# Reordering the instruction lists of a fused attention and expert kernel: ramp, border and last pair

## The edit

In stage 1 ScalarE first copies one element, so that its activation table is loaded before any data is there. The low parts of blocks 2 and 3 of x, which GpSimd made, are shared: GpSimd takes one half, VectorE the other. On ScalarE the four `base` tiles, the copy of W2's high part and `high_weights(0)` leave the block loop; `high_weights(0)` comes behind the last fold copy, pieces 1 to 3 go to stage 2. VectorE makes the key sums right after its block loop and no weight pieces in stage 1; GpSimd makes pieces 0 and 7, VectorE 1 to 6 within stage 2. The strings of the first stage-2 block are reordered. At the border, each early score product waits only for the last reader of its own bank. In the last pair GpSimd takes the output steps 0, 2, 4 instead of 1, 3, 5, and steps 6 and 7 change tiles.

```diff
@@ sync
             for n in range(E):
                 if n == RAW:
                     sp.wait_ge(lo_ready.sem, lo_ready.at(NB - 3))
+                    sp.wait_ge(lo_near.sem, lo_near.at(NB - 1))
@@ gpsimd, stage 1
             def split_low(b):
-                for half in range(2):
-                    pool.wait_ge(hi_ready.sem, hi_ready.at(b, half + 1))
-                    pool.tensor_tensor(xT_lo[:, b % 2, half, :], ...)
+                pool.wait_ge(hi_ready.sem, hi_ready.at(b, 1))
+                pool.tensor_tensor(share(xT_lo[:, b % 2, :, :], b, 0), ...)
@@ vector, stage 1
                 for bank in range(2):
                     features(b, bank)
                 if b + 2 < NB:
+                    split_near(b + 2, 1)
                     moments(b + 2)
...
-                if b == 2:
-                    (w2_lo)
+            (w2_lo)
+            dve.wait_ge(kv_read.sem, kv_read.at(NB - 1))
+            (kscol, kv, kshead)
             (scaled_sim, sn)
-            for n in range(WEIGHTS_EARLY):
-                low_weights(n)
-            dve.wait_ge(kv_read.sem, kv_read.at(NB - 1))
-            (kscol, kv, kshead)
-            low_weights(WEIGHTS_EARLY)
@@ scalar, stage 1
+            act.wait_ge(ones_set, 1)
+            act.activation(touched[:, :], ones[:, 0:1], ACT.Copy)
             split_high(0)
             split_high(1)
             for b in range(NB):
                 for bank in range(2):
                     scaled_queries(b, bank)
-                if b in (1, 2):
-                    for tile in range(2 * b - 2, 2 * b):
-                        base(tile)
-                if b == NB - 1:
-                    fold_copy(1)
-                    high_weights(0)
                 for bank in range(2):
                     exps(b, bank)
...
                 if b == 2:
                     fold_copy(0)
-                    (w2_hi)
+            fold_copy(1)
+            (w2_hi)
             act.wait_ge(feat_turned, 1)
             act.activation(featT, featT_bank, ACT.Copy).then_inc(featT_copied, 1)
-            for n in range(1, RAW):
-                high_weights(n)
+            for tile in range(FIRST):
+                base(tile)
             fold_copy(2)
+            high_weights(0)
             for half in range(2):
                 act.wait_ge(gw_done, half + 1)
@@ stage 2, first block
-PE_START = """... hidden+1:1 message+1 h2_transpose mlp+1:0 gate expert:0 expert:1 mlp+1:1 expert:2 ...
+PE_START = """... hidden+1:1 message+1 mlp+1:0 h2_transpose mlp+1:1 gate expert:0 expert:1 expert:2 ...
-DVE_START = """low_weights+3 den+1:0 den+1:1 den+1:2 hidden_low:0 hidden_low:1 stats:0:0 stats:0:1 aggr:0 ...
+DVE_START = """den+1:0 den+1:1 den+1:2 hidden_low:0 hidden_low:1 stats:0:0 stats:0:1 aggr:0 centre_message:0
+    centre_message:1 f_low+1 low_weights+1 stats:1:0 ... router:6 low_weights+2 f_low+2 combine:2 ...
-ACT_START = """hidden_high:0 hidden_high:1 high_weights+4 f_high+1 scale_message base+2 ...
+ACT_START = """high_weights+1 hidden_high:0 hidden_high:1 high_weights+2 f_high+1 high_weights+3 scale_message base+1 ...
-POOL_START = """residual residual+1 ksum_product+1 scale_features+1 ksum_product+2 rstds:0 ...
+POOL_START = """low_weights ksum_product+1 residual scale_features+1 ksum_product+2 rstds:0 ...
@@ stage 3
+        def step(p, r):
+            odd = r % 2 if p < PAIRS - 1 or r < STEPS - 2 else 1 - r % 2
+            return 2 * p + odd, r // 2
-    BY_POOL = (1, 3, 5)
+    BY_POOL = [(1, 3, 5)] * (PAIRS - 1) + [(0, 2, 4)]
-                if k == 0:
-                    pe.wait_ge(second["exp_done"].sem, second["exp_done"].at(second["early_chunks"] - 1))
+                if k < 4:
+                    pe.wait_ge(second["exp_done"].sem, second["exp_done"].at(second["last_in_bank"](k)))
```

More of the change, by code:

```diff
@@ L34 @@
 PAIR_TILES = 2
-WEIGHTS_EARLY = 2
+LOW_BY_POOL = (0, 7)
 PAIR = PAIR_TILES * P
@@ L123, in stage1 @@
     ident, ones = t["ident"], t["ones"]
-    w_raw, raw, raw_in, w_high, w_split = t["w_raw"], t["raw"], t["raw_in"], t["w_high"], t["w_split"]
+    w_raw, raw, raw_in, w_high = t["w_raw"], t["raw"], t["raw_in"], t["w_high"]
     rstd, grow, shift = t["rstd"], t["grow"], t["shift"]
@@ L146, in stage1 @@
         w2_raw = c.sb("w2_raw", [P, 4, C])
+        touched = c.sb("touched", [P, 1])
         wq_raw = w_raw[:, RAW - 1, 0:2 * C].rearrange("p (h n) -> p h n", h=2)
@@ L199, in stage1 @@
         hi_ready = c.flag("hi_ready", 2)
-        lo_near = c.flag("lo_near", 2)
-        lo_ready = c.flag("lo_ready", 2)
+        lo_near = Tally(c.sem("lo_near"), [2, 2, 1, 1])
+        lo_ready = c.flag("lo_ready", 1)
         q_done = c.flag("q_done", 2)
@@ L212, in stage1 @@
         ks_copied = c.sem("ks_copied")
-        kv_masked = c.sem("kv_masked")
         kv_turned = c.sem("kv_turned")
@@ L337, in split_low @@
             def split_low(b):
-                for half in range(2):
-                    pool.wait_ge(hi_ready.sem, hi_ready.at(b, half + 1))
-                    pool.tensor_tensor(xT_lo[:, b % 2, half, :], xT(b)[:, half, :], xT_hi[:, b % 2, half, :].bitcast(F32),
-                                       ALU.subtract).then_inc(lo_ready.sem, 1)
+                pool.wait_ge(hi_ready.sem, hi_ready.at(b, 1))
+                pool.tensor_tensor(share(xT_lo[:, b % 2, :, :], b, 0), share(xT(b), b, 0), share(xT_hi[:, b % 2, :, :], b, 0).bitcast(F32),
+                                   ALU.subtract).then_inc(lo_ready.sem, 1)
             row_scales(0)
@@ L350, in gpsimd @@
             row_scales(3)
+            base_scales(2)
+            base_scales(3)
             pool.wait_ge(gate_dve, 1)
@@ L356, in gpsimd @@
             pool.tensor_tensor(simn[:, 2, :], simn[:, 0, :], t["minus_one"][:, 0:E], ALU.pow).then_inc(gate_pool, 1)
+            pool.wait_ge(ks_steps, 1)
+            for half in range(2):
+                pool.tensor_scalar(ksdiag[:, half, :], ident[:, :], kscol[:, half:half + 1], None, ALU.mult).then_inc(ks_diag, 1)
             pool.wait_ge(gate_act, 1)
@@ L360, in gpsimd @@
             pool.tensor_tensor(t["sig"][:, :], gates[:, 0, :], t["minus_one"][:, 0:E], ALU.pow).then_inc(gate_pool, 1)
-            base_scales(2)
-            base_scales(3)
             pool.wait_ge(vec_in, 64)
             pool.tensor_tensor(t["b12"][:, :], b1b[:, :], b2b[:, :], ALU.add).then_inc(tables, 1)
-            pool.wait_ge(ks_steps, 1)
-            for half in range(2):
-                pool.tensor_scalar(ksdiag[:, half, :], ident[:, :], kscol[:, half:half + 1], None, ALU.mult).then_inc(ks_diag, 1)
         def vector(dve):
@@ L385, in split_near @@
                 dve.wait_ge(hi_ready.sem, hi_ready.at(b, k + 1))
-                dve.tensor_tensor(share(xT_lo[:, b, :, :], b, k), share(xT(b), b, k), share(xT_hi[:, b, :, :], b, k).bitcast(F32),
+                dve.tensor_tensor(share(xT_lo[:, b % 2, :, :], b, k), share(xT(b), b, k), share(xT_hi[:, b % 2, :, :], b, k).bitcast(F32),
                                   ALU.subtract).then_inc(lo_near.sem, 1)
@@ L430, in vector @@
                     dve.tensor_copy(simn[:, 0, :], misc[0][:, 0:E]).then_inc(gate_dve, 1)
-                if b == 2:
-                    dve.wait_ge(w2_split, 1)
-                    dve.tensor_tensor(t["w2_lo"][:, :, :], w2_raw[:, :, :], t["w2_hi"][:, :, :].bitcast(F32), ALU.subtract).then_inc(w2_split, 1)
+            dve.wait_ge(w2_split, 1)
+            dve.tensor_tensor(t["w2_lo"][:, :, :], w2_raw[:, :, :], t["w2_hi"][:, :, :].bitcast(F32), ALU.subtract).then_inc(w2_split, 1)
+            dve.wait_ge(kv_read.sem, kv_read.at(NB - 1))
+            dve.tensor_copy(kscol[:, :].unsqueeze(2), kvp[:, :, P:V1]).then_inc(ks_steps, 1)
+            dve.tensor_tensor(kv[:, :, :], kvp[:, :, 0:P], headmask[:, :].unsqueeze(1).to_broadcast([P, 2, P]),
+                              ALU.mult).then_inc(ks_steps, 1)
+            dve.wait_ge(ks_steps, 1)
+            dve.tensor_tensor(kshead[:, :, :], headsel[:, :].unsqueeze(1).to_broadcast([P, 2, HEADS // 2]),
+                              kscol[:, :].unsqueeze(2).to_broadcast([P, 2, HEADS // 2]), ALU.mult).then_inc(ks_steps, 1)
             dve.wait_ge(gate_pool, 3)
@@ L537, in scalar @@
                     fold_copy(0)
-                    act.wait_ge(w2_in, 16)
-                    act.activation(t["w2_hi"][:, :, :], w2_raw[:, :, :], ACT.Copy).then_inc(w2_split, 1)
+            fold_copy(1)
+            act.wait_ge(w2_in, 16)
+            act.activation(t["w2_hi"][:, :, :], w2_raw[:, :, :], ACT.Copy).then_inc(w2_split, 1)
             act.wait_ge(feat_turned, 1)
@@ L562, in project_q @@
                     if i % 2 == 0:
-                        pe.wait_ge(lo_near.sem, lo_near.at(min(b, 1), i // 2 + 1 if b == 0 else None))
+                        pe.wait_ge(lo_near.sem, lo_near.at(b, i // 2 + 1 if b == 0 else None))
                         pe.wait_ge(q_copied.sem, q_copied.at(b - 2, i + 2))
@@ L643, in tensor @@
             fold_weights(2)
```

(86 more changed lines are left out.)

13 lines of the change are left out of this document (1 added, 12 removed).

## The computation

```python
x  = layernorm(x)                       # x: (4, 2048, 256); eight heads of 32
q  = x @ Wq; f = elu(q) + 1             # f is both queries and keys, q / L the values
KV = sum_s f_s q_s ; Ksum = sum_s f_s   # over the whole sequence, per head
msg = (f KV / (f . Ksum)) @ Wm
x  = x0 + x + LN(msg) + LN(relu(msg @ W1) @ W2)
h  = layernorm(x)                       # router with sigmoid gates: mask and softmax over 8 experts
q, k, v = sum_e mask_e * (h @ W_e)      # 8 experts, each 256 x (128 + 128 + 128)
o  = causal_attention(q, k, v)          # one head of 128, sequences of 1024
x  = x + h + sum_e mask_e route_e * (o @ Wo_e)
```

## The kernel as it stood

| | |
|---|---|
| median of 3 runs | 329.77 us (327.51 to 329.86) |
| profiled execution, slowest core | 328.61 us, span 327.1 us (core 1) |
| spans of the eight cores | 324.1, 327.1, 323.0, 326.0, 324.4, 323.2, 325.3, 322.9 us |
| busy on core 1: PE, DVE, ACT, POOL | 89%, 72%, 37%, 50% |
| PE busy, 30 to 40 us | 4.68 us of 10 |
| granted clock of PE, 30 to 40 us, 40 to 50 us | 0.91, 0.74 |
| low part of a piece of x (`kT_lo`), POOL, 2 of 128x512 | 2.57 us |
| PE a_qp (q projection) waits for POOL kT_lo, two waits | 1.9 us |
| low part of a weight piece (`w_lo`), DVE | 1.08 us |
| last output sums: DVE x L1763 waits for POOL x L1672, three waits | 2.0 us, longest 0.9 |

### Its profile

The page is one execution under the profiler, slowest core; times in us unless marked ns, Lnnn a source line. Parts: engine busy times, 40 slices in busy tenths (PEclk is TensorE's granted clock), DMA queues, the critical chain, the costliest instruction groups (busy, mean ns, idle before and its releaser), DMA issues.

```text
span 327.1 us, 7284 instructions; the slowest of 8 cores (322.9 to 327.1 us)
## 1 busy us (share of the span) xinstructions
PE 289.6 (89%) x1970; PEld 271.9 (83%) x1970; DVE 235.4 (72%) x609; ACT 122.2 (37%) x281; POOL 164.1 (50%) x316
## 2 busy tenths in 40 slices
PE   8869299959984999999999999999999978999992
PEld 7757277959974999999899999999999957779871
DVE  1767078669867578778778778768786867787564
ACT  3378335532240223323313402420403257584441
POOL 3189543565569348458458446535503026353064
PEclk9999879979995999999999999999999999999998
DMA  5996913000000000000000000000000000000101
GB/s 166 289 249 99 302 64 130 3 0 0 4 1 2 0 3 0 3 1 0 2 3 0 4 1 0 2 3 0 2 1 3 0 2 2 0 32 3 35 1 63
DMA packets 5702, 12.06 MB, mean 37 GB/s; under 512 B 800, under 2 KB 2976, under 8 KB 5536
## 3 DMA queue, kind: packets, MB, share of 16 engines
q1 hardware_dynamic: 5664, 11.61, 12.3%
HBM read 10.56 MB, written 1.05 MB: 36 GB/s over the span
## 4 chain that ended last, share of the span: by engine, by line
PE 55%; DVE 12%; issue 12%; DMA 7%; SPq 4%; ACT 3%; POOL 3%; DVEq 1%; POOLq 0%; ACTq 0%
PE b_X L105 22%; PE b_F L105 13%; PE c_S L105 7%; DMA raw_early<-Wkvq 7%; PE c_Y L105 3%; DVE b_acc L1326 2%; PE c_T L1796 2%; PE c_T L105 2%; SPq L270 1%; DVE b_bn L1201 1%; PE a_kvp L579 1%; PE b_F L1406 1%; DVE x L1240 1%; PE b_F L1420 1%; SPq L267 1%
## 5 line engine op out<-in xcount | busy, mean ns | idle before, releaser
L105 PE MATMUL b_X<-w_lo,b_h2T_hi 128*128 128x384 f32 (+1 forms) x256 | 82.4, 322 | 3.1 <-DVE b_acc L1326 2.0
L105 PE MATMUL b_X<-w_hi,b_h2T_hi 128*128 128x384 f32 (+1 forms) x256 | 79.7, 312 | 0.0
L105 PE MATMUL b_X<-w_hi,b_h2T_lo 128*128 128x384 f32 (+1 forms) x256 | 79.6, 311 | 0.0
L1326 DVE SCALAR_TENSOR_TENSOR b_acc<-b_X,b_mask,b_acc 128x384 f32<-128x384 f32 x112 | 59.0, 543 | 19.5 <-PE b_X L105 14.3
L105 PEld LDWEIGHTS b_X<-w_lo,b_h2T_hi 128*128 128x128 f32 x256 | 48.9, 191 | 5.0 <-issue 4.5
L105 PEld LDWEIGHTS b_X<-w_hi,b_h2T_hi 128*128 128x128 f32 x256 | 48.8, 191 | 0.2
L105 PEld LDWEIGHTS b_X<-w_hi,b_h2T_lo 128*128 128x128 f32 x256 | 48.7, 190 | 0.0
L965 POOL TENSOR_SCALAR b_ve<-b_mv 128x2 f32<-128x2 f32 x24 | 5.9, 245 | 50.6 <-DVE b_mv L1210 50.0
L1672 POOL TENSOR_TENSOR x<-x,c_term 128x256 f32<-128x256 f32 x24 | 17.7, 736 | 26.2 <-ACT c_term L1712 23.9
L967 POOL TENSOR_TENSOR b_rstd<-b_ve,minus_half 128x2 f32<-128x2 f32 x24 | 17.8, 740 | 3.6
L1119 ACT ACTIVATE b_expo<-b_gated 128x16 f32<-128x16 f32 x8 | 1.7, 214 | 43.6 <-DVE b_gated L1305 43.6
(11 more groups left out here) (290 smaller groups left out, 861.0 us busy)
## 6 DMA issues: line engine op xcount, KB each, us to landing
x<-x_in SPq DMA_DIRECT2D x3, 512.0 KB, 10.9
raw_early<-Wkvq SPq DMA_DIRECT2D x4, 384.0 KB, 23.2
w_raw<-Wkvq SPq DMA_DIRECT2D x4, 384.0 KB, 14.5
w_raw<-xT_in SPq DMA_DIRECT2D x2, 512.0 KB, 10.4
wo_raw<-Wo SPq DMA_DIRECT2D x1, 1024.0 KB, 4.8
out<-x SPq DMA_DIRECT2D x4, 256.0 KB, 2.5
a_xT<-xT_in SPq DMA_DIRECT2D x2, 256.0 KB, 3.9
x<-x_in SPq DMA_DIRECT2D x2, 256.0 KB, 4.8
```

Source lines behind the costliest of these rows:

```text
L105: last = eng.matmul(out, a, b, start=(begin and i == 0), stop=(end and i == n - 1))
L1326: dve.scalar_tensor_tensor(out=acc[:, b % 2, i, 0:w], in0=X[k % 4][:, 0:w], scalar=mask[:, b % 2, i, e:e + 1], in1=acc[:, b % 2, i, 0:w], ...
```

## Measured

Change in run time: -1.4%.

The changed kernel takes 325.16 us (median of 4 runs) against 329.81 us beside it: a ratio of 0.9862, interval 0.983 to 0.9895, so 1.4% faster. On another chip it took 323.55 us against 328.98 us, 0.9846 (0.9809 to 0.9883). The forecast of 321.0 us, range 317.5 to 324.5, was 4.2 us too fast; in the repeat on the other chip it was 2.6 us too fast, and the time lay inside the range.

What follows compares the result with a forecast made beforehand. The last block's key sums were taken to bound the ramp; core 2's 323.0 us less 2.6, then savings of 0.7, 0.7 and 0.3 against 0.7 lost, gave a span near 319.5; with 1.5 to 2 more, 321.0 us, range 317.5 to 324.5.

Steps and rivals of the forecast that it cites:

- the last sums begin near 33.5 us at full clock: Ramp, last block's key sums on core 1: to begin near 33.5 us instead of 41.1, at full clock.
- about 8.5 us gained on core 1: Ramp on core 1: 7.6 us from the earlier sums plus 1.8 us from full clock, less up to 1 us.
- 1 us back for a fold: Ramp on core 1: up to 1 us taken off the gain where the fold still waits for the first expert piece.
- cores 1 and 2 both near 320.4 us: Span: core 2, from 323.0 us, gains 1.3 us of TensorE's wait and about 1.3 us from the earlier projection, 2.6 in all.
- one more expert piece on VectorE in the first stage-2 block costs about 0.7 us: First stage-2 block: a loss of about 0.7 us for one more expert piece made by VectorE there.
- 0.7 us saved ahead of the denominators: Ahead of the denominators: taking the expert piece (1.08 us) out there saves about 0.7 us.
- should end alike: Spans of cores 1 and 2: to end alike near 320.4 us, before the smaller savings and the extra piece's cost.
- The forecast for the slowest span: All terms together: a slowest span near 319.5 us, with 1.5 to 2 us more between span and time.
- 0.7 us from the last pair of output tiles: End of the kernel: the last pair's new order saves about 0.7 us of a 0.9 us wait.
- 0.3 us from the border of stages 2 and 3: Border of stages 2 and 3: the change there saves 0.3 us.

## Looking back

### Why the prediction was wrong

**Main cause of the gain: ScalarE's wait for the first expert piece no longer stands ahead of the last exponentials.** (A piece is one of the eight parts of the experts' weights, each split into a high part by ScalarE and a low part.) ScalarE takes its list in order; the copy of the piece waited for a DMA, 5.65 us on core 1, and exponentials whose input was ready stood behind it. TensorE had nothing to do for 6.42 us, the granted clock from 36 to 45 us was 0.63, and the last key sums took 3.78 us for 1.95. The changed kernel starts stage 2 at 42.9 us for 52.5 on core 1. With that copy alone put back ahead of the exponentials the kernel took 329.5 us for 323.6, the time of the kernel before (329.0 beside it). The Trainium skill, PSUM — Partial Sum Buffer, section "Engine vs sequencer instructions", says that ScalarE's queue is strictly first in, first out; the trace agrees, with exponentials that start at 39.7 us in that run and at 31.1 us where the copy is behind them.

**This part of the forecast was right.** It had the last sums begin near 33.5 us at full clock and about 8.5 us gained on core 1: they began at 33.8 us, took 1.95 us, and stage 2 started 9.6 us earlier. The forecast kept 1 us back for a fold that might still wait for the piece; the piece was there at 38.09 us, and nothing waited. By the forecast's own terms core 1 would have had a span of 327.1 - 8.5 - 1.0 = 317.6 us; it came out at 318.9 us, with a start 1.1 us better and later steps 2.5 us worse. The forecast put cores 1 and 2 both near 320.4 us, which its terms give for core 2 alone.

**First failed step: the first stage-2 block was put down as even, "one more expert piece on VectorE in the first stage-2 block costs about 0.7 us", set against 0.7 us saved ahead of the denominators.** The two were to cancel, and nothing was put down for the clock. Instead the way from the first matmul of stage 2 to the third block grew by 2.8 us (85.6 to 88.4, the medians of eight cores; 88.3 on another chip). TensorE's idle time in it, which is what the two terms are about, grew by only 0.6 us (12.1 to 12.7). The larger part is that the same 530 matmuls took longer: 73.8 us before and 76.0 us after on core 1. Most of that is the clock. Both kernels have stretches at a granted clock of 0.50 there, but before, part of it fell into TensorE's longest wait (4.7 us); after, the waits are shorter (2.5 us at most on core 1) and TensorE works all through the low clock. By an estimate from the traces (TensorE's busy time in each half microsecond, times what the clock lacked of 1.00) its matmuls lost 3.4 us before and 4.9 us after, 4.2 us on the other chip. So of the 2.8 us about 0.6 are waits, 0.8 to 1.5 the low clock, and the rest stays open.

What a piece costs was forecast about right. With VectorE's pieces in stage 2 left out (with TensorE's work kept the same in size) TensorE's idle time fell by 3.2 us for the five of the kernel before and by 3.5 us for the six of the changed one, 0.6 each. The whole stretch fell by 2.9 us (to 82.7) and by 5.3 us (to 83.0), and the kernels by 2.6 and 5.7 us; the two differ in matmul time, since the time lost to the clock rose from 3.4 to 4.7 us in the first and fell from 4.2 to 3.3 us in the second. Where the low clock falls is thus not a fixed price of a piece, and no experiment held it still. The kernel before made three pieces in stage 1, on core 1 between 42.2 and 46.5 us, beside TensorE's last key sums and folds, where VectorE still had idle time left (0.96 and 0.57 us). In the changed kernel those sums run from 33.8 us on, before the first piece is copied at 38.1 us, so this place is lost with the stall (read from the timelines, not tried). That the new list orders lost the time, or GpSimd's late residual, was tried and not borne out: with the old orders and the new distribution of the pieces the stretch was 91.1 us, and with the residual moved into GpSimd's idle time the kernel was 1.9 us slower. The earlier start of stage 2 accounts for 0.9 us of it at most: with the stall put back the stretch was still 87.5 us.

**Second failed step: cores 1 and 2 "should end alike", and with them the slowest.** The forecast worked out two cores, with the DMA wait as their difference. The spread stayed at 4.6 us (318.5 to 323.1), since the slowest of eight follows the latest start, the waits and the lowest clock. Core 4, now the slowest, starts stage 2 at 45.6 us, 2.7 us after core 1. From 24 to 40 us it was granted 0.81 of the clock (columns: stretch, length, busy time of PE, PEld, DVE, ACT and POOL, clock, DMA share, GB/s):

```profile
24.00:40.00 16.00, 15.75 (x93) 13.11 (x94) 10.16 (x26) 9.80 (x21) 10.27 (x16) 0.81 0.71 179
```

Its last sums began 1.4 us after those of core 1 and took 2.31 us for 1.95, and from their start to stage 2 it needed 10.4 us for 9.1. The clock is not the only cause of a late start: core 2 had 1.00 in that time and started stage 2 at 45.1 us. Core 4 then took 89.6 us to the third block, TensorE idle for 14.4 us of it, where core 1 took 88.4 and 12.4 us. In the repeat on another chip core 5 was the slowest with 323.0 us: TensorE had waited 2.8 us for ScalarE's first scaled queries, and from 98 to 135 us its clock was 0.88. Its stretch to the third list, 91.0 us, was the longest of the eight, not by idle time (11.9 us for a median of 12.7) but by the clock, to which it lost 9.6 us for 4.2. The forecast for the slowest span missed by 3.6 us (323.1 for 319.5), which it had from core 2 (stage 2 at 44.5 us, 86.7 us to the third list): core 4 started 1.1 us later than that and took 2.9 us longer to the third list. That stretch, forecast as even, cost the eight cores 1.4 to 4.0 us.

**The end of the kernel: right direction, other shares.** The forecast had 0.7 us from the last pair of output tiles, which was to take most of a 0.9 us wait, and 0.3 us from the border of stages 2 and 3. From the last expert product to the end of the span it was 64.6 us before and 62.9 us after on core 1, 1.6 us. No experiment took the two apart, but the timelines do: from the last expert product to VectorE's first sum of the last pair it was 47.4 us before and 46.2 us after, 1.2 us, where TensorE's waits ahead of the first score products shrank from 1.8 us to 0.5 us; from there to the end it was 17.2 and 16.8 us, 0.4 us. The wait of 0.9 us for GpSimd is still there (0.88 us); the one that is gone is another, 0.53 us, before the last two sums. The change also moves stage 2's last transposes (`last_turn`) ahead of the second score step, which the diff above leaves out.

**The loading of the activation table ahead of the data brought nothing.** It began at 1.34 us instead of 5.20, but the projection began at 9.17 us in both, since its weights' split waited for TensorE's column sums.

### What to carry to other kernels

An engine that works through one fixed list must not hold a wait for a late DMA ahead of work that the critical chain needs; put such a copy behind the last step that the chain takes from that engine, and judge it on each core, because the landing differs from core to core. Work done beside a stall is free only as long as the stall is there: before removing one, list what other engines did in its shadow and price each piece where it will stand afterwards. Price it by leaving it out there, for a wait that a trace names (VectorE's 1.5 us for GpSimd here) can be cured without any gain. Split what such an experiment gives into TensorE's idle time and its matmul time: if the granted clock fell in other places, the difference of two times is not the price of the work. And where the slowest of eight cores is the metric, carry the forecast through the spread of the cores' starts and clocks, not through the core that was slowest before.

### What the runs showed of the hardware

- The granted clock takes a value between its two levels of 1.2 and 2.4 GHz: 0.81 for 16 us on core 4 with PE busy 15.75 us of 16, so not after idling; the matmuls of the key sums were 308 ns in the median there and 275 ns on core 1. The Trainium skill, TensorE: Matmul & The Clock Gate, section "Seeing it yourself", tells of a current limiter that grants 13/16 of the clock (0.8125) in kernels that use several cores of a die; the row agrees with that figure, and no run here shows what triggers it. The page has it take a whole die (four cores); here it did not hold the four alike: cores 4 and 5 had 0.81 from 24 to 42 us, cores 6 and 7 had 1.00 from 24 to 34 us and 0.81 from 36 to 40 us, each in its own time. By contrast the clock of 0.63 before the change, 36 to 45 us on core 1, came with PE idle for 6.42 us: it was 1.00 from 36 to 38 us and 0.50 from 40 to 44 us.
- The clock also fell to 0.50 behind shorter waits: on core 1 of the changed kernel at about 58, 75 and 92 us, with waits of 2.5, 1.9 and 2.1 us ahead of it. How often it does so differs between cores of one execution: in the repeat the estimated loss in the stretch to the third list was 3.4 us on four cores, 5.0 us on one, 7.9 and 8.0 us on two and 9.6 us on the slowest.
- One low part of a weight piece (128x768) took 0.95 us on VectorE and 1.82 us on GpSimd. Six of them (5.7 us) cost TensorE 3.5 us of idle time, in a stretch where VectorE was busy 49.6 us of 67.5: the 27% of idle time did not hide them.
